# Fewer semaphore increments, one name for both halves of a buffer, and a store at the end of each tile

**Profile.** How to read it: one execution, slowest core, us unless ns; L and a number is a source line. 1 busy time by engine, 2 the same in 40 slices (tenths; PEclk the granted TensorE clock), 3 DMA queues, 4 the chain that set the end, 5 groups by cost and what they waited for, 6 DMA issues and landing times.

```text
span 2233.6 us, 22487 instructions; the slowest of 8 cores (2216.1 to 2233.6 us)
## 1 busy us (share of the span) xinstructions
PE 1560.0 (70%) x8676; PEld 725.9 (32%) x8676; DVE 546.8 (24%) x746; ACT 423.3 (19%) x601; POOL 84.8 (4%) x68
## 2 busy tenths in 40 slices
PE   1003225842975896898948978989479879895798
PEld 0001102420543342343533423435334334353343
DVE  4654563002043201102143002021430020204300
ACT  1001002212302310311132202112222031122230
POOL 0000000000003000000030000000300000003000
PEclk7556567975985998998958988989679989896799
DMA  5777797772121245342211453422204444222044
GB/s 177 279 268 237 266 271 221 259 246 110 57 80 54 75 138 164 114 138 70 76 58 39 150 166 115 136 75 78 72 19 151 153 130 144 82 76 76 10 148 144
DMA packets 218496, 297.31 MB, mean 133 GB/s; under 512 B 6164, under 2 KB 194582, under 8 KB 215064
## 3 DMA queue, kind: packets, MB, share of 16 engines
q1 hardware_dynamic: 188056, 253.93, 35.9%
q10 hardware_dynamic: 30336, 41.95, 5.8%
HBM read 262.31 MB, written 33.55 MB: 132 GB/s over the span
## 4 chain that ended last, share of the span: by engine, by line
PE 56%; DMA 22%; DVE 11%; ACT 5%; issue 3%; POOL 2%; SPq 0%; DVEq 0%; ACTq 0%; POOLq 0%
PE PSB L391 16%; PE PSB L346 16%; PE PSB L472 10%; PE PSB L491 5%; DMA w1b<-w1q_s 3%; PE PSB L758 3%; DMA w2q_s<-xsq 3%; DMA vaug<-w2t 3%; PE SA L228 2%; DMA h<-w1t 2%; DMA w2b<-w2q_s 2%; POOL psb L608 2%; DMA w1q_s<-xsq 1%; DMA vaug<-wvt 1%; DMA xres<-xfm 1%
## 5 line engine op out<-in xcount | busy, mean ns | idle before, releaser
L346 PE MATMUL PSB<-xhat,w1b 128*128 128x512 bf16 x2048 | 482.8, 398 | 147.2 <-DMA w1b<-w1q_s 118.7
L391 PE MATMUL PSB<-h,w2b 128*128 128x512 bf16 x2048 | 461.8, 384 | 23.7 <-DMA w2b<-w2q_s 21.5
L346 PEld LDWEIGHTS PSB<-xhat,w1b 128*128 128x128 bf16 x2048 | 203.0, 101 | 408.6 <-issue 195.8
L391 PEld LDWEIGHTS PSB<-h,w2b 128*128 128x128 bf16 x2048 | 197.0, 99 | 271.1 <-issue 49.0
L351 ACT ACTIVATE h<-PSB,b1s 128x512 bf16<-128x512 f32 x256 | 176.0, 688 | 530.3 <-PE PSB L346 303.0
L402 DVE SCALAR_TENSOR_TENSOR xres<-PSB,xres 128x512 f32<-128x512 f32 x64 | 44.2, 691 | 891.2 <-PE PSB L396 792.1
L472 PE MATMUL PSB<-xhat,pjb 128*64 128x512 bf16 x1024 | 229.9, 389 | 11.9 <-DVE xhat L268 11.9
L472 PEld LDWEIGHTS PSB<-xhat,pjb 128*64 128x64 bf16 x1024 | 114.7, 112 | 126.5 <-issue 23.2
L222 PE MATMUL SA<-xsq,onesmean 128*1 128x512 bf16 x96 | 34.6, 499 | 124.9 <-ACT xsq L211 106.1
L491 PE MATMUL PSB<-pjb,xhat 128*64 128x512 bf16 x512 | 112.9, 382 | 4.1 <-DVE vaug L498 4.1
L498 DVE CAST vaug<-PSB 64x512 bf16<-64x512 f32 x64 | 43.7, 683 | 292.9 <-PE PSB L491 289.9
(11 more groups left out here) (122 smaller groups left out, 981.9 us busy)
## 6 DMA issues: line engine op xcount, KB each, us to landing
w1b<-w1q_s SPq DMA_DIRECT2D x64, 1024.0 KB, 6.8
w2b<-w2q_s SPq DMA_DIRECT2D x64, 1024.0 KB, 6.8
h<-w1t SPq DMA_DIRECT2D x16, 2048.0 KB, 8.8
vaug<-w2t SPq DMA_DIRECT2D x32, 1024.0 KB, 6.8
pjb<-wk_s SPq DMA_DIRECT2D x10, 1024.0 KB, 5.9
xres<-xfm SPq DMA_DIRECT2D x8, 1024.0 KB, 7.2
pjb<-wq_s SPq DMA_DIRECT2D x8, 1024.0 KB, 10.5
pjb<-wv_s SPq DMA_DIRECT2D x8, 1024.0 KB, 6.8
```

Of the source, the lines that this page charges most:

```text
L346: lambda e, lhs=lhs, c=c, pview=pview: e.matmul(pview, lhs, xhat[:, c * T:(c + 1) * T], start=(c == 0), stop=(c == NCH - 1)),
L391: lambda e, buf=buf, c2=c2, pview=pview: e.matmul(pview, buf[:, c2 * 128:(c2 + 1) * 128], h[:, c2 * T:(c2 + 1) * T], start=(c2 == 0), stop ...
```

**Old kernel.**

| | before |
|---|---|
| time, two runs | 2235.85 and 2438.06 us |
| profiled execution, time | 2235.15 us |
| profiled execution, span of its slowest core | 2233.6 us |
| spans of the eight cores | 2216.1 to 2233.6 us |
| TensorE (PE) busy | 1560.0 us, 70% of the span |
| VectorE (DVE) busy | 546.8 us, 24% |
| ScalarE (ACT) busy | 423.3 us, 19% |
| chain that ended last | PE 56%, DMA 22%, DVE 11%, ACT 5%, issue 3% |

**Reference program.**

```python
def _quantize(W):
    gamma = jnp.mean(jnp.abs(W))
    return jnp.clip(jnp.round(W / (gamma + EPS)), -1.0, 1.0)
# _L0_ffn_ref: h = relu(x @ quantize(W1).T + b1); out = h @ quantize(W2).T + b2
# _L0_attn_ref: q, k, v = x @ Wq.T, x @ Wk.T, x @ Wv.T; 16 heads of 64; allowed is
#   (same block of 64, or query or key among the first 16) and causal; softmax; @ Wo.T
x = x + 0.5 * _L0_ffn_ref(_layernorm(x, axis=-1), W1, b1, W2, b2)
x = x + _L0_attn_ref(_layernorm(x, axis=-1), Wq, Wk, Wv, Wo)
x = x + 0.5 * _L0_ffn_ref(_layernorm(x, axis=-1), W1, b1, W2, b2)
```

**Modification.** Three things change. After all operations are recorded, `sparsify_incs` keeps, on the engines' own semaphores, only those increments whose value some operation waits for, and renumbers the waits; DMA semaphores stay as they are. The names `xb_lo` and `xb_hi` go, and every reader of the bf16 copy names `xb`. The two stores of a tile are issued together, after the last `ffn2`.

```diff
--- before.py
+++ after.py
@@ -82,7 +82,7 @@
         for w in writes:
             self.last_w[w] = me
             self.readers[w] = []
-        self.ops[eng].append((fn, waits, inc, semname))
+        self.ops[eng].append((fn, waits, inc, semname, self.count[semname]))
 
     def settle(self, resources, semname):
         me = (semname, self.count.get(semname, 0))
@@ -92,7 +92,34 @@
 
     def final_wait(self, semnames):
         waits = [(s, self.count.get(s, 0)) for s in semnames]
-        self.ops["scalar"].append((None, waits, 0, "scalar"))
+        self.ops["scalar"].append((None, waits, 0, "scalar", 0))
+
+    def sparsify_incs(self):
+        waited = {}
+        for eng in ENGINES:
+            for op in self.ops[eng]:
+                for s, v in op[1]:
+                    waited.setdefault(s, set()).add(v)
+        comp = set(ENGINES)
+        rank = {}
+        for s in list(waited):
+            if s in comp:
+                rank[s] = {v: i + 1 for i, v in enumerate(sorted(waited[s]))}
+        new_ops = {}
+        for eng in ENGINES:
+            lst = []
+            for fn, waits, inc, semname, myval in self.ops[eng]:
+                nw = []
+                for s, v in waits:
+                    if s in rank:
+                        nw.append((s, rank[s][v]))
+                    else:
+                        nw.append((s, v))
+                if semname in rank and inc:
+                    inc = 1 if myval in waited.get(semname, ()) else 0
+                lst.append((fn, nw, inc, semname, myval))
+            new_ops[eng] = lst
+        self.ops = new_ops
 
 
 def build_nc():
@@ -210,19 +237,19 @@
         def ln(xr, xrname, glob):
             em.op("scalar", lambda e: e.activation(xsq[:, 0:2048], xr[:, 0:2048],
                                                    AF.Copy),
-                  reads=["xr_lo"], writes=["xb", "xb_lo"])
+                  reads=["xr_lo"], writes=["xb"])
             em.op("scalar", lambda e: e.activation(xsq[:, 2048:4096], xr[:, 2048:4096],
                                                    AF.Copy),
-                  reads=["xr_hi"], writes=["xb", "xb_hi"])
+                  reads=["xr_hi"], writes=["xb"])
             em.op("vector", lambda e: e.tensor_tensor(xsq[:, 4096:8192], xsq[:, 0:4096],
                                                       xsq[:, 0:4096], ALU.mult),
-                  reads=["xb_lo", "xb_hi"], writes=["sq"])
+                  reads=["xb"], writes=["sq"])
             for c in range(NCH):
                 em.op("tensor",
                       lambda e, c=c: e.matmul(SA[0:1, 0:T], onesmean[:],
                                               xsq[:, c * T:(c + 1) * T],
                                               start=(c == 0), stop=(c == NCH - 1)),
-                      reads=["xb_lo" if c < 4 else "xb_hi", "onesmean"], writes=bk(0))
+                      reads=["xb", "onesmean"], writes=bk(0))
             for c in range(NCH):
                 em.op("tensor",
                       lambda e, c=c: e.matmul(SA[0:1, 512:512 + T], onesmean[:],
@@ -261,8 +288,7 @@
                       lambda e, c=c: e.tensor_tensor(xhat[:, c * T:(c + 1) * T],
                                                      xsq[:, c * T:(c + 1) * T],
                                                      mb16[:], ALU.subtract),
-                      reads=["xb_lo" if c < 4 else "xb_hi", "mb16"],
-                      writes=[f"xhs{c}"])
+                      reads=["xb", "mb16"], writes=[f"xhs{c}"])
             for c in range(NCH):
                 em.op("vector",
                       lambda e, c=c: e.tensor_tensor(xhat[:, c * T:(c + 1) * T],
@@ -373,7 +399,7 @@
                         if side_jobs:
                             side_jobs.pop(0)()
 
-        def ffn2(xr, xrname, glob, store_t=None):
+        def ffn2(xr, xrname, glob):
             def w2dma(k):
                 src = bass.AP(w2q_s.tensor, k * 8 * 128 * 512,
                               [[512, 128], [128 * 512, 8], [1, 512]])
@@ -403,15 +429,6 @@
                           xr[:, k * T:(k + 1) * T], pview, 0.5, xr[:, k * T:(k + 1) * T],
                           ALU.mult, ALU.add),
                       reads=bank + [f"xr_{half}"], writes=[f"xr_{half}"])
-                if store_t is not None and (k == 3 or k == 7):
-                    hf = 0 if k == 3 else 1
-                    dst = bass.AP(yout.tensor, (hf * 4) * 128 * TOK + store_t * T,
-                                  [[TOK, 128], [128 * TOK, 4], [1, T]])
-                    dma(lambda e, dst=dst, xr=xr, hf=hf: e.dma_start(
-                        dst, xr[:, hf * 4 * T:(hf * 4 + 4) * T].rearrange(
-                            "p (c k) -> p c k", c=4)),
-                        reads=[f"xr_{half}"], writes=[f"yout{store_t}{hf}"],
-                        sem=f"ys{hf}")
                 if glob:
                     gview = SA[:, 0:16] if k % 2 == 0 else SA[:, 512:528]
                     gbank = bk(0 + k % 2)
@@ -436,9 +453,9 @@
                     w2dma(k + 2)
 
 
-        def ffn(xr, xrname, glob, store_t=None):
+        def ffn(xr, xrname, glob):
             ffn1(xr, xrname, glob)
-            ffn2(xr, xrname, glob, store_t=store_t)
+            ffn2(xr, xrname, glob)
 
         def proj(glob):
             stream_q = [("q", 0), ("q", 1), ("k", 0), ("k", 1), ("v", 0), ("v", 1)]
@@ -993,19 +1010,19 @@
                     attn(t, xr, xrname)
                 if "s2" not in dbg:
                     ln(xr, xrname, False)
-                    ffn(xr, xrname, False, store_t=t)
-                else:
-                    for hf in range(2):
-                        dst = bass.AP(yout.tensor, (hf * 4) * 128 * TOK + t * T,
-                                      [[TOK, 128], [128 * TOK, 4], [1, T]])
-                        dma(lambda e, dst=dst, xr=xr, hf=hf: e.dma_start(
-                            dst, xr[:, hf * 4 * T:(hf * 4 + 4) * T].rearrange(
-                                "p (c k) -> p c k", c=4)),
-                            reads=[f"xr_{'lo' if hf == 0 else 'hi'}"],
-                            writes=[f"yout{t}{hf}"], sem=f"ys{hf}")
+                    ffn(xr, xrname, False)
+            for hf in range(2):
+                dst = bass.AP(yout.tensor, (hf * 4) * 128 * TOK + t * T,
+                              [[TOK, 128], [128 * TOK, 4], [1, T]])
+                dma(lambda e, dst=dst, xr=xr, hf=hf: e.dma_start(
+                    dst, xr[:, hf * 4 * T:(hf * 4 + 4) * T].rearrange(
+                        "p (c k) -> p c k", c=4)),
+                    reads=[f"xr_{'lo' if hf == 0 else 'hi'}"],
+                    writes=[f"yout{t}{hf}"], sem=f"ys{hf}")
 
         em.final_wait(["ys0", "ys1"])
 
+        em.sparsify_incs()
         for e in ENGINES:
             if e != "sync":
                 sems[e] = E(nc.semaphore(f"sem_{e}"))
@@ -1014,7 +1031,7 @@
         block = E(nc.Block())
 
         def emit(engobj, ename):
-            for fn, waits, inc, semname in em.ops[ename]:
+            for fn, waits, inc, semname, _v in em.ops[ename]:
                 for (e2, v) in waits:
                     engobj.wait_ge(sems[e2], v)
                 if fn is not None:
```

**Outcome.** The edit saved 0.91% of the run time.

The kernel after took 2217.69 us (median of 9 runs, 2215.76 to 2220.1), the kernel before 2239.64 us (median of 8 runs). The ratio is 0.9909, 95% interval [0.9898, 0.9921]: 0.9% faster, about 20 us. Executions in which a die ran at a clearly lower clock, as in the one of 2438.06 us, are left out of every ratio, while the medians quoted take in all runs.

What follows compares the result with a forecast made beforehand. It took TensorE's feed-forward stages to be bound by the matmul stream itself. Its terms, 13.5 + 3 + 5 - 7 - 3, made about 12 us slower than 2235, so 2246 us, 8 in 10 between 2226 and 2262 us.

Steps and rivals of the forecast that it cites:

- Both loads of the next tile would wait for 2 MB of stores: Between tiles, both loads of xres wait for two megabytes of stores instead of one: 4.5 us at each of three changes, 13.5 us lost.
- 3 us more at the end: At the end of the span, two last stores instead of one take 3 us more than the 4.5 us before.
- The wait for `w2b` behind the store goes: In the feed-forward stage of each of four tiles, TensorE's 1.72 us wait for a w2b load disappears: 7 us gained.
- The joined `xb` costs 5 us: In some four normalizations at low clock, all eight mean matmuls follow the upper conversion, sums of squares start later: 5 us lost.
- Fewer increments give 0 to 5 us: Over the whole kernel, small matmuls and short chains gain 0 to 5 us; streamed feed-forward stages gain next to nothing.
- the rival that they hold back dense streams by 35 us: Increments cost 4 ns on each of some 8,700 matmuls: 35 us gained, time near 2215 us; no separate chance given.

**Why the prediction was wrong.**

It forecast 2246 us, about 11 us slower than the 2235 us that it started from, in 2226 to 2262 us; the kernel took 2217.69 us, some 20 us faster than the kernel before.

The main cause of the measured outcome is the store of the lower half of `xres`, which no longer stands ahead of a weight load in the in-order DMA queue. With only the stores moved the kernel took 2222.63 us, ratio 0.992 [0.9896, 0.9945]: nearly all of the 0.9909 that the three changes gave together. The four second-layer stages that contain a store fell from 62.9 to 59.2 us each, 14.5 us together, and the three without one stayed at 59.2 us. With the other two changes made and the stores left in their old place the kernel took 2236.36 us, ratio 0.9975 [0.9955, 0.9994], so the moved stores are worth about 15 of the 20 us there too. The next largest effect is TensorE's clock in the normalizations: the joined `xb` (one name for both halves, so that the means wait for the whole copy) keeps it up, with the increments left out it falls again in many of them, and some 3 us of gain are left beside the stores (1496.0 us with only the stores moved against 1493.1 us with all three changes, from the first output projection on, one execution each, so this small part is not firmly shown).

Step by step:

- **Both loads of the next tile would wait for 2 MB of stores, 4.5 us for each of three tile changes, 13.5 us lost.** This is the step that failed: it measured nothing. It read "issued together" off the source, as if both left at the end of the stage. In this in-order queue the lower store, whose data had long been final, went out at 1747.95 us, 0.46 us behind the last weight load and 14.0 us before the stage's last matmul. So the next tile's loads had one store in front of them, as before. With the stores moved alone the three gaps between tiles took 83.2 us against 83.4 us before.
- **3 us more at the end.** Wrong for the same reason. From the last matmul to the end of the span it was 5.4 us in both (2228.18 to 2233.6 and 2210.19 to 2215.6 us).
- **The wait for `w2b` behind the store goes, 7 us gained.** The mechanism was right and the size half of the truth: 14.5 us. It took one wait of 1.72 us for all; another in the same trace was 2.82 us, and the stages with a store were 60.9 to 65.4 us long against 59.2 us without, 3.7 us each on the mean. Of that, 2.4 us is idle time and 1.3 us slower matmuls: in 21 of 32 stages TensorE's clock fell behind the wait, and in one of them 32 matmuls took 8.75 us instead of 7.08 us. The comparison of stages with and without the store was there in the trace of the kernel before. Queueing the store behind the load, still mid-stage, gave the same (2224.26 us, ratio 0.993 [0.9912, 0.9948]), so the loss was the order and not the megabyte.
- **The joined `xb` costs 5 us.** Wrong in sign. It was priced by the order of the dependences, as if the clock were the same either way. Between tiles it does cost, 84.7 against 83.4 us for three. But after attention the early four matmuls had split TensorE's idle time, and the clock fell to 1.2 GHz in the sums that follow. With `xb` joined alone the granted clock there was 1.00, against 0.83 and 0.84 before, the clock also fell less often behind the waits for `w2b` (5 stages instead of 21), and the kernel took 2222.24 us, ratio 0.9925 [0.9906, 0.9944].
- **Fewer increments give 0 to 5 us, and the rival that they hold back dense streams by 35 us.** Alone they gave nothing, ratio 0.9998 [0.9972, 1.0024]: a chunk of 32 matmuls takes 7.08 us with them and without. The rival fell; its 4 ns for each matmul came from no row, and that its 2215 us lies close to the measured time is chance. What was overlooked is that they are not neutral beside another change: with `xb` joined, leaving them out took the ratio from 0.9925 to 0.9975, some 11 us, and in more than half of the normalizations after attention the clock was again at the lower level (18 of 32 gaps between the output projection and the next feed-forward stage at 17.8 or 17.9 us, where all but one had been 15.4).

So the sum comes out with measured terms, as an estimate: nothing for the tile changes and the end instead of 16.5 us lost, 14.5 us gained at the waits instead of 7, some 3 us gained for `xb` and the increments together instead of 2 lost, which is 17.5 us; the opening, the time until the first output projection, was 2.9 us shorter in the traced execution, for no reason that a run shows.

The three parts do not add. From the first output projection on, the moved stores alone took off 13.8 us and the joined `xb` alone 14.3 us, but both together 21.8 us, since the joined `xb` had already taken 5.2 us out of the stages with a store, mostly by a clock that fell less often.

What stays open is why the clock falls behind one idle time and not behind another of the same length, and how the increments bear on it. Without them ScalarE's copy behind the last attention matmuls starts 0.13 us earlier, and the output projection's wait before its first matmul is 0.82 or 1.20 us instead of 0.95 or 1.32 us; that is a hint and no proof. Whether the kernel with late stores, joined `xb` and every increment kept is faster than the kernel after is open too: its stages were 5.1 us shorter, its opening 8.3 us longer, and the ratios 0.9897 [0.9856, 0.9938] and 0.9909 [0.9898, 0.9921] do not tell the two apart. Late stores with the increments left out and the two names kept was not run.

**What to carry to other kernels.**

In an in-order queue like this one, put an entry that waits for a slow producer behind the loads that are already due; moving a store "to the end" only sets its place in the queue, and it still leaves as soon as that place comes up. Before pricing a wait from one instance, compare all stages that have the suspect with those that lack it; the difference also holds what a wait does to the clock of the matmuls behind it. Where TensorE runs in short bursts, an earlier start of part of the work can cost more than it saves, as it did here, so look at the granted clock of the stretch that follows, and time a harmless-looking clean-up together with what it ships with, as well as alone.

**What the runs showed of the hardware.**

- Four matmuls started early, with idle times of 2.06 and 1.37 us around the next four, were followed by eight at 3.24 us; without them, after one idle time of 3.02 us, the same eight took 1.89 us. In the kernel after, which also leaves increments out, the same order behind the same 3.02 us took 3.15 us, at a granted clock of 0.65 over the stretch, where another of its normalizations had 1.00.
- Increments that nobody waits for cost nothing measurable in a stream: 32 matmuls of 512 columns in 7.08 us both ways. Behind sixteen short matmuls that take 0.64 us, ScalarE started 0.22 us after the last with an increment on each, and 0.09 us with those left out.
- After a wait of 1.74 us a chunk of 32 matmuls took 8.75 us at a granted clock of 0.80; after 1.75 us, with `xb` joined alone, 7.07 us at 1.00.
- A load issued about 1.8 us after its buffer came free (1746.06 to 1747.91), behind a store of 1 MB, made TensorE wait 2.82 us; with a store of the same 1 MB issued just behind the load that chunk had no wait, and the stages took 59.3 us against 59.2 us without a store.
